# Causal maxima on one Trainium2 core: from a mask matmul on TensorE to a mask added by VectorE in the maximum instruction

**Profile.** The page is one execution under the profiler, slowest core; times in us unless marked ns, Lnnn a source line. Parts: engine busy times, 40 slices in busy tenths (PEclk is TensorE's granted clock), DMA queues, the critical chain, the costliest instruction groups (busy, mean ns, idle before and its releaser), DMA issues. The chain is left out here.

```text
span 2432.3 us, 37243 instructions
## 1 busy us (share of the span) xinstructions
PE 2312.3 (95%) x13558; PEld 1015.2 (42%) x13660; DVE 1918.6 (79%) x4133; ACT 1433.0 (59%) x2820; POOL 276.1 (11%) x398
## 2 busy tenths in 40 slices
PE   5999999999999999999999999979899998999898
PEld 3543333333333433333333333332355554666354
DVE  4898989888988889998889888851377765788675
ACT  2326777777777776777777776756411111676553
POOL 4320000000000001000000000011111111000553
PEclk9988999999999999999999999989999998999999
DMA  5761210001101103200001000011112100000001
GB/s 154 241 201 44 56 34 23 12 1 34 34 5 33 34 20 88 55 23 12 12 12 51 1 6 6 6 32 32 41 28 54 28 26 1 1 1 1 1 27 44
DMA packets 93798, 91.99 MB, mean 38 GB/s; under 512 B 10528, under 2 KB 81072, under 8 KB 93616
## 3 DMA queue, kind: packets, MB, share of 16 engines
q1 hardware_dynamic: 93616, 89.62, 12.6%
HBM read 55.37 MB, written 33.82 MB: 37 GB/s over the span
## 5 line engine op out<-in xcount | busy, mean ns | idle before, releaser
L1062 ACT ACTIVATE pb<-ps 128x512 f32<-128x512 f32 (+3 forms) x2304 | 1088.2, 586 | 465.5 <-PE ps L1000 463.3
L1109 DVE TENSOR_REDUCE mx<-ps 128x1 f32<-128x512 f32 (+3 forms) x2176 | 1233.5, 634 | 152.7 <-PE ps L963 150.2
L1000 PE MATMUL ps<-qb,kb 98*128 98x512 bf16 (+3 forms) x2304 | 798.4, 365 | 12.7 <-ACT pb L1062 7.6
L963 PE MATMUL ps<-kb,qb 96*128 96x512 bf16 (+3 forms) x2176 | 753.3, 367 | 12.5 <-DVE mx L1109 10.2
L1015 PE MATMUL ps<-pb,vb 128*32 128x512 f32 (+2 forms) x4608 | 516.4, 566 | 0.8 <-POOL pb L1148 0.8
L1000 PEld LDWEIGHTS ps<-qb,kb 98*128 98x128 bf16 x2304 | 218.7, 97 | 390.9 <-ACT pb L1062 221.9
L963 PEld LDWEIGHTS ps<-kb,qb 96*128 96x128 bf16 x2176 | 207.5, 98 | 336.2 <-DVE mx L1109 189.5
L1148 POOL TENSOR_SCALAR_AFFINE_SELECT pb<-pb 128x512 f32<-128x512 f32 x128 | 81.2, 635 | 1437.5 <-ACT pb L1062 1437.5
L1015 PEld LDWEIGHTS ps<-pb,vb 128*32 128x32 f32 x4608 | 120.6, 109 | 238.3 <-issue 138.8
L627 PE MATMUL ps<-w_e,xt_c 128*128 128x512 f32 x256 | 117.3, 602 | 0.0
L627 PE MATMUL ps<-w_e,xt_d 128*128 128x512 f32 x256 | 114.6, 596 | 0.0
(11 more groups left out here) (264 smaller groups left out, 1859.4 us busy)
## 6 DMA issues: line engine op xcount, KB each, us to landing
qb<-q_parts SPq DMA_DIRECT2D x192, 64.0 KB, 2.5
kb<-k_parts SPq DMA_DIRECT2D x192, 64.0 KB, 2.8
v_ones<-v_a SPq DMA_DIRECT2D x8, 1024.0 KB, 5.7
vb<-v_ones SPq DMA_DIRECT2D x32, 256.0 KB, 3.4
attn_sums<-ob SPq DMA_DIRECT2D x32, 256.0 KB, 2.2
q_parts<-part SPq DMA_DIRECT2D x24, 256.0 KB, 3.6
k_parts<-part SPq DMA_DIRECT2D x24, 256.0 KB, 2.9
x_a<-in_L_attn_x SPq DMA_DIRECT2D x8, 512.0 KB, 3.9
```

Source lines behind the costliest of these rows:

```text
L963: pe.matmul(ps[:, bank, 0:wide], qb[0:KROWS, n % QSLOTS, j, s * P:(s + 1) * P], kb[g % 2][0:KROWS, j, b * T:b * T + wide], start=True, sto ...
L1000: pe.matmul(ps[:, u % SSLOTS, o:T], kb[g % 2][0:SROWS, j, c * P:(c + 1) * P], qb[0:SROWS, n % QSLOTS, j, o:T], start=True, stop=True).then ...
L1062: act.activation(pb[:, q % PSLOTS, j, o:T], ps[:, u % SSLOTS, o:T], ACT.Exp).then_inc(sem["probs"], 1)
L1109: dve.tensor_reduce(mx[:, n % 2, j, s, at:at + 1], ps[:, bank, 0:wide], AX, ALU.max).then_inc(sem["max_used"], 1)
```

**Timings so far.**

| | before |
|---|---|
| median of 3 runs | 2431.58 us (2431.51 to 2436.72) |
| the profiled execution | 2433.99 us, span 2432.3 us |
| TensorE matmul busy | 2312.3 us, 95% of the span |
| VectorE busy | 1918.6 us, 79% |
| ScalarE busy | 1433.0 us, 59% |
| GpSimd busy | 276.1 us, 11% |
| granted TensorE clock, mean | 0.979 |

**Task.**

```python
x = x + _L0_attn_ref(_layernorm(x), Wq, Wk, Wv, Wout)
...
a = jnp.einsum('bqhd,bkhd->bhqk', q, k) / Dh ** 0.5
mask = jnp.tril(jnp.ones((1, 1, Lq, Lq), dtype=jnp.bool_))
a = jnp.where(mask, a, NEG_INF)
a = jax.nn.softmax(a, axis=-1)
o = jnp.einsum('bhqk,bkhd->bqhd', a, v)
```

**Patch.** The unit of the diagonal squares is gone. The key block with the diagonal is one unit per head, `(s + 1) * 128` keys wide, and its matmuls carry no mask. For these units VectorE uses `tensor_tensor_reduce`, which adds `own_mask` (float32: zeros, and the triangular 128x128 mask in the last 128 columns) to the scores, writes the sum as bf16 to one of two scratch tiles `masked`, and gives the maximum of the sum as its accumulator output to `mx`. Each such instruction also waits until the one two before it has ended, since it writes the same scratch tile. The model in `attend_order` gives these units the same cost formula as the others, and the order is laid out anew.

```diff
-MAXIMA = [u for n, t in enumerate(ORDER) for s in range(SUB)
-          for u in [(n, s, b, j) for b in range(t + 1) if b < t or s for j in range(G)] + [(n, s, DIAGONAL)]]
+MAXIMA = [(n, s, b, j) for n, t in enumerate(ORDER) for s in range(SUB) for b in range(t + 1) for j in range(G)]
...
+def max_width(n, s, b):
+    return T if b < ORDER[n] else (s + 1) * P
...
-            if b == DIAGONAL:
-                wide, pe = T, start + 0.235 + G * P / 2400
-            else:
-                wide = T if b < ORDER[n] else s * P
-                pe = start + wide / 2400
+            wide = max_width(n, s, b)
+            pe = start + wide / 2400
             dve = max(dve, pe + HOP) + wide / 960 + 0.065
...
-        mask4 = sb("mask4", [P, G, P], BF16)
+        own_mask = sb("own_mask", [P, T])
+        masked = sb("masked", [P, 2, T], BF16)
...
-                        wide = T if b < t else s * P
+                        wide = max_width(n, s, b)
                         bank = ring_bank(st)
                         pe.matmul(ps[:, bank, 0:wide], qb[0:KROWS, n % QSLOTS, j, s * P:(s + 1) * P],
                                   kb[g % 2][0:KROWS, j, b * T:b * T + wide], start=True, stop=True).then_inc(sem["max_ps"], 1)
-                    elif st[0] == DIAGONAL:
...
-                        bank = ring_bank(st)
-                        pe.matmul(ps[:, bank, :], k.identb[:, :], mask4[:, :, :].rearrange("p j n -> p (j n)"), start=True, stop=False)
-                        for j in range(G):
-                            mm = pe.matmul(ps[:, bank, j * P:(j + 1) * P], qb[0:KROWS, n % QSLOTS, j, s * P:(s + 1) * P],
-                                           kb[g % 2][0:KROWS, j, t * T + s * P:t * T + (s + 1) * P], start=False, stop=(j == G - 1))
-                        mm.then_inc(sem["max_ps"], 1)
...
-                        wide = T if b < t else s * P
-                        at = 2 + b if b < t else 1
-                        dve.tensor_reduce(mx[:, n % 2, j, s, at:at + 1], ps[:, bank, 0:wide], AX, ALU.max).then_inc(sem["max_used"], 1)
-                    elif u[0] == DIAGONAL:
-                        s = u[2]
-                        dve.tensor_reduce(mx[:, n % 2, :, s, 0], ps[:, bank, :].rearrange("p (j n) -> p j n", j=G), AX,
-                                          ALU.max).then_inc(sem["max_used"], 1)
-                        if s == SUB - 1:
+                        wide = max_width(n, s, b)
+                        to = mx[:, n % 2, j, s, b:b + 1]
+                        if b < t:
+                            dve.tensor_reduce(to, ps[:, bank, 0:wide], AX, ALU.max).then_inc(sem["max_used"], 1)
+                        else:
+                            m = mask_no[u]
+                            if m >= 2:
+                                dve.wait_ge(sem["max_used"], ring_no[mask_units[m - 2]] + 1)
+                            dve.tensor_tensor_reduce(out=masked[:, m % 2, 0:wide], in0=ps[:, bank, 0:wide], in1=own_mask[:, T - wide:T], scale=1.0,
+                                                     scalar=MASKED, op0=ALU.add, op1=ALU.max, accum_out=to).then_inc(sem["max_used"], 1)
+                        if (s, b, j) == (SUB - 1, t, G - 1):
                             dve.wait_ge(sem["max_used"], i + 1)
...
-                            ch.link(dve.tensor_reduce(nm[:, :, :], mx[:, n % 2, :, :, 0:2 + t], AX, ALU.max))
+                            ch.link(dve.tensor_reduce(nm[:, :, :], mx[:, n % 2, :, :, 0:1 + t], AX, ALU.max))
```

More of the change, by code:

```diff
@@ L297 @@
 CHUNKS = [(n, c) for n, t in enumerate(ORDER) for c in range(SUB * (t + 1))]
-DIAGONAL = "d"
-MAXIMA = [u for n, t in enumerate(ORDER) for s in range(SUB)
-          for u in [(n, s, b, j) for b in range(t + 1) if b < t or s for j in range(G)] + [(n, s, DIAGONAL)]]
+MAXIMA = [(n, s, b, j) for n, t in enumerate(ORDER) for s in range(SUB) for b in range(t + 1) for j in range(G)]
 CHUNK_NO = {x: i for i, x in enumerate(CHUNKS)}
@@ L331, in step @@
         for u in maxima[done:done + PER_STEP]:
-            order.append((DIAGONAL,) + u[:2] if u[2] == DIAGONAL else ("m",) + u)
+            order.append(("m",) + u)
         done += len(maxima[done:done + PER_STEP])
@@ L440, in attend_order @@
             n, s, b = u[:3]
-            if b == DIAGONAL:
-                wide, pe = T, start + 0.235 + G * P / 2400
-            else:
-                wide = T if b < ORDER[n] else s * P
-                pe = start + wide / 2400
+            wide = max_width(n, s, b)
+            pe = start + wide / 2400
             dve = max(dve, pe + HOP) + wide / 960 + 0.065
             m_free.append(dve + RELEASE)
-            if (s, b) == (SUB - 1, DIAGONAL):
+            if (s, b, u[3]) == (SUB - 1, ORDER[n], G - 1):
                 dve += 0.9
                 max_end[n] = dve
-            order.append((DIAGONAL if b == DIAGONAL else "m",) + (u[:2] if b == DIAGONAL else u))
+            order.append(("m",) + u)
             at["m"] += 1
@@ L505, in with_mix @@
     first = len(ORDER) - NT
-    ends = max(i for i, st in enumerate(order) if st[0] in ("m", "t", DIAGONAL))
+    ends = max(i for i, st in enumerate(order) if st[0] in ("m", "t"))
     put = {last[first - 1]: [("mix", "weights")], last[first + 1]: [("mix", "den", 0)], last[first + 3]: [("mix", "in", 0)],
@@ L754, in attend @@
     order = with_mix(project_order() + attend_order())
-    ring = [st for st in order if st[0] in ("m", "t", DIAGONAL)]
+    ring = [st for st in order if st[0] in ("m", "t")]
     ring_no = {u: i for i, u in enumerate(ring)}
+    mask_units = [u for u in ring if u[0] == "m" and u[3] == ORDER[u[1]]]
+    mask_no = {u: i for i, u in enumerate(mask_units)}
     tile_units = {}
@@ L776, in attend @@
         ob = sb("ob", [P, OSLOTS, T])
-        mx = sb("mx", [P, 2, G, SUB, 2 + NT - 1])
-        mask4 = sb("mask4", [P, G, P], BF16)
+        mx = sb("mx", [P, 2, G, SUB, NT])
+        own_mask = sb("own_mask", [P, T])
+        masked = sb("masked", [P, 2, T], BF16)
         nm = sb("nm", [P, G, SUB])
@@ L905, in ring_bank @@
                     return RING + i % MSLOTS
-                seen_k, seen_v, masked = set(), set(), set()
+                seen_k, seen_v = set(), set()
                 def keys_here(g, i):
@@ L1071, in _ @@
                 ch = Chain(dve, sem["dve"])
-                for j in range(G):
-                    dve.tensor_copy(mask4[:, j, :], k.mask_qk[:, :]).then_inc(sem["mask"], 1)
-                ch.link(dve.memset(mx[:, :, :, 0, 1], MASKED))
+                dve.memset(own_mask[:, 0:T - P], 0.0).then_inc(sem["mask"], 1)
+                dve.tensor_copy(own_mask[:, T - P:T], k.mask_qk[:, :]).then_inc(sem["mask"], 1)
+                dve.wait_ge(sem["mask"], 2)
                 mch = Chain(dve, sem["m_dve"])
```

**Estimate beforehand.** The prediction took TensorE to bound the stage: 2431.6 us, less 27.8 for the mask matmuls, plus 13 for VectorE's accumulator form as felt by TensorE, gives 2417 us, range 2398 to 2458.

**Outcome.** Change in run time: -0.58%.

The changed kernel takes 2421.86 us (median of 8 runs, 2416.76 to 2426.54) against 2437.35 us for the kernel before (8 runs, 2431.51 to 2443.91). The ratio is 0.9942, 95% interval 0.9929 to 0.9955, so it is faster by 14 us of 2431.6. The prediction was 2417 us.

What follows compares the result with a forecast made beforehand.

Steps and rivals of the forecast that it cites:

- What bounds the stage: Stage where the change acts, 250 to 1500 us: TensorE bounds it, busy all but about 12 of 1250 us; VectorE 89%.
- The mask matmul: TensorE, 128 diagonal units: removing each unit's 512 mask columns takes off 128 x 0.217 = 27.8 us, nearly all on the path.
- VectorE's added work: VectorE's diagonal key block maxima: accumulator estimated at 63 ns for each of 512 instructions, 32 us in all; second input free.
- The share of four tenths: From VectorE to TensorE through four ring banks: four tenths of the added 32 us reaches TensorE, 13 us.
- The sum: Whole kernel: 2431.6 - 27.8 + 13 = 2417 us.
- The strongest way to be slower: VectorE: accumulator form costs 0.2 us more per instruction, 102 us, setting the pace; half felt gives 2455 us; slower 0.32.

**Why the prediction came out right in time, with two of its terms too large.**

The main cause of the measured 14 us: TensorE no longer streams the mask's 512 columns for each of 128 diagonal units, 27 us of its work, and about half of this is given back as waits between matmuls. TensorE, ScalarE and VectorE run through a fixed order and are coupled by PSUM banks: three that ScalarE empties of scores and four that VectorE empties of maxima. With the mask matmul alone left out and the order kept, the kernel took 9 us less (ratio 0.9962); laid out anew for that work 17 us less (0.9930); with one unit per head and plain reduces 22 us less (0.9909); with the mask added in VectorE's maximum instruction, which is the change, 14 us less (0.9942).

**What bounds the stage.** The prediction said TensorE, from its 99% busy time between 250 and 1500 us. That is true only in part, and here the reading failed: a 512-column matmul is recorded at 382 ns, and the next one starts most often 218 ns after it, so waits of up to 0.16 us per matmul count as busy. From the first score matmul to the last maximum matmul (1421 us before, 1408 us changed) 23.9 us of columns are gone, and the time outside the columns grew by 10.7 us in the changed kernel, 7.9 us with plain reduces and 16.4 us where only the mask matmul was left out. Of these, 6.3, 6.8 and 10.4 us lie in front of score matmuls.

**The mask matmul, 128 x 0.217 = 27.8 us "nearly all on the path".** The size of the work was right, that it lay nearly all on the path was not. Without any accumulator in play the gain was 9 to 22 us, according to the order and the form of the units. Part of the mask matmul's time was spent while a bank was not yet free anyway, a score bank above all: without it and in the same order, the weight loads of the score matmuls waited 200.1 us for ScalarE instead of 155.0 us between 250 and 1500 us. The prediction named the banks that VectorE empties and said nothing of those that ScalarE empties.

**VectorE's added work, 63 ns for each of 512 instructions, four tenths felt, 13 us.** That it costs less than the change gains was right, its size was not. The two-input form does run at the reduce's rate, 685 ns recorded at 512 wide against 682. The accumulator read is an instruction of its own, recorded at 83 ns, but the starts of neighbouring instructions lie only 13 to 19 ns further apart than with reduces (611 against 598 ns at 512 wide), about 7 us in all instead of 32. The Trainium skill, "VectorE: DVE Perf Modes", section "Two Vector instructions with no wait between them", states that an operation which also writes its accumulator is two instructions; the trace agrees, with 512 such reads behind 512 add-and-maximum instructions. With plain reduces in place of the new instructions the stretch was 2.8 us shorter and the timed kernel 8 us faster, give or take 4. The share of four tenths fits the first figure (2.8 of 7) and not well the second; no run settles it, since a memset of one column behind each of the new instructions added only 4 us to VectorE's work and moved neither the stretch nor, beyond its interval, the time.

**The sum.** The prediction had 27.8 off and 13 back, 2417 us. The runs have 22 off and 8 back. Both terms were 5 to 6 us too large and cancelled, which is luck: the measured ratio times 2431.6 gives 2417.5 us.

**What it left out: the order.** The change also lays out the whole sequence anew, and the prediction gave this no term. The new instructions in the old order took 1.0058 of the time before, 14 us slower than before; the old instructions in the new order 1.0170, 41 us slower. A single constant of the model, set to a cost read from recorded durations, cost the changed kernel 12 us. Another order from the same model (maxima 10 score units less ahead) moved the kernel before by 6.6 us and the changed one not beyond its interval (3.4 us). So some us of any comparison of this size are the fit of an order; with both kernels laid out in that other way the change was still worth 11 us (0.9955), so the gain does not hang on one pair of orders. Which of all orders is best was not tried, and what in them makes the difference of 7 us stays open.

**The strongest way to be slower** was an accumulator form 0.2 us dearer. At 13 to 19 ns this was far off. The real danger lay in the order, and had the sequence not been laid out anew the change would have been a loss.

**What to carry to other kernels.**

Work taken off the busiest engine of a coupled pipeline is worth its size only as far as the other engines' banks are free: here 9 to 22 of 27 us. Where a fixed order is made by a model, judge a change with the order laid out for it; a cost read from recorded durations, which overlap, made the order 12 us worse here, so measure the pace from start to start. Read how full an engine is from gaps between starts against the columns that it streams, not from busy time.

**What the runs showed of the hardware.**

- VectorE's small instructions overlap with their neighbours: with an accumulator read, recorded at 83 ns, an add-and-maximum takes 13 to 19 ns more of pace than a reduce, and a memset of one column, recorded at 59 ns, adds 7 to 9 ns. A 512-wide reduce is recorded at 682 ns and the next starts after 598 ns.
- An add-and-maximum of 512 float32 elements from PSUM with a float32 tile in SBUF, written as bf16, is recorded at 685 ns; a reduce of one input at 682 ns.
- A 512-column matmul is recorded at 382 ns, and the next starts most often 218 ns after it (granted clock 1.00, 2.4 GHz), so busy time counts waits of up to 0.16 us as work.
